# A convolution and Fourier block on one core: middle image rows first in the row stage, the last depthwise taps inside it, and other places for one inverse transform and four 1x1 chunks

**Profiler page.** How to read it: one execution, slowest core, us unless ns; L and a number is a source line. 1 busy time by engine, 2 the same in 40 slices (tenths; PEclk the granted TensorE clock), 3 DMA queues, 4 the chain that set the end, 5 groups by cost and what they waited for, 6 DMA issues and landing times.

```text
span 3723.5 us, 45716 instructions
## 1 busy us (share of the span) xinstructions
PE 3196.8 (86%) x17184; PEld 2336.6 (63%) x17184; DVE 2706.3 (73%) x3305; ACT 2007.5 (54%) x3251; POOL 479.0 (13%) x264
## 2 busy tenths in 40 slices
PE   5498988989988899888888889899898998989979
PEld 4257576565766657566575665757666585665738
DVE  5779586796857868587785867968578685786833
ACT  4554745556465564655537455464655546556352
POOL 0002021020200202011020210202012030120302
PEclk9699998999999999999999999999999999999999
DMA  4255656565655655656556565665556565566566
GB/s 137 60 184 187 198 177 196 170 198 181 193 172 178 195 190 187 192 181 189 185 179 190 190 196 171 192 188 189 173 181 195 179 198 175 171 201 193 181 180 193
DMA packets 539355, 676.38 MB, mean 182 GB/s; under 512 B 46944, under 2 KB 440320, under 8 KB 539136
## 3 DMA queue, kind: packets, MB, share of 16 engines
q1 hardware_dynamic: 539136, 673.46, 57.6%
HBM read 404.90 MB, written 268.44 MB: 181 GB/s over the span
## 4 chain that ended last, share of the span: by engine, by line
DVE 49%; PE 28%; ACT 13%; issue 5%; DMA 5%; SPq 0%; DVEq 0%; POOL 0%; ACTq 0%
DVE xr L965 30%; PE pslot L520 18%; DVE xs L1131 6%; DVE fxl L1117 4%; DVE fxl L952 3%; DMA cols<-rows_to_columns 3%; ACT staged L851 2%; PE pslot L714 2%; ACT pix L831 2%; DVE Z L1064 2%; ACT fxh L737 2%; DVE Z L1066 2%; DMA rows_to_columns<-staged 2%; PE pslot L601 2%; ACT eh L835 1%
## 5 line engine op out<-in xcount | busy, mean ns | idle before, releaser
L965 DVE SCALAR_TENSOR_TENSOR xr<-padded,dw_sb,xr 128x1024 f32<-128x1024 f32 x1024 | 1408.8, 1429 | 1.5
L505 POOL TENSOR_TENSOR xs<-xs,turned 128x512 f32<-128x512 f32 (+1 forms) x256 | 477.8, 1869 | 3236.1 <-ACT turned L825 3186.4
L952 DVE TENSOR_TENSOR fxl<-xs,fxh 128x1024 fp32r<-128x1024 f32 x256 | 307.9, 1222 | 419.4 <-ACT fxh L737 419.2
L737 ACT ACTIVATE fxh<-xs 128x1024 fp32r<-128x1024 f32 x256 | 269.5, 1061 | 327.9 <-PE pslot L520 327.9
L520 PE MATMUL pslot<-eh,wah 128*128 128x256 f32 (+1 forms) x1152 | 344.6, 299 | 114.6 <-DVE xs L1131 65.1
L520 PE MATMUL pslot<-fxh,wrh 128*128 128x512 f32 x1024 | 422.8, 413 | 22.5 <-DVE fxl L952 22.5
L520 PE MATMUL pslot<-fxh,pwh 128*128 128x512 f32 x1024 | 415.9, 406 | 8.6 <-DVE fxl L1117 8.6
L1131 DVE SCALAR_TENSOR_TENSOR xs<-pslot,po_b,xs 128x512 f32<-128x512 f32 x512 | 358.5, 739 | 85.1 <-PE pslot L520 85.1
L824 ACT ACTIVATE turned<-pslot 128x504 f32<-128x504 f32 (+1 forms) x256 | 147.2, 575 | 502.6 <-PE pslot L520 502.6
L520 PE MATMUL pslot<-fxl,wrh 128*128 128x512 f32 x1024 | 410.4, 401 | 0.0
L520 PE MATMUL pslot<-fxh,wrl 128*128 128x512 f32 x1024 | 409.2, 400 | 0.0
(11 more groups left out here) (104 smaller groups left out, 5187.8 us busy)
## 6 DMA issues: line engine op xcount, KB each, us to landing
xs<-in_x SPq DMA_DIRECT2D x128, 1024.0 KB, 7.3
xs<-in_x SPq DMA_DIRECT2D x480, 256.0 KB, 4.0
out_y<-xs SPq DMA_DIRECT2D x480, 256.0 KB, 2.8
rows_to_columns<-staged SPq DMA_DIRECT2D x256, 256.0 KB, 3.4
cols<-rows_to_columns SPq DMA_DIRECT2D x128, 512.0 KB, 5.2
columns_to_rows<-staged SPq DMA_DIRECT2D x128, 512.0 KB, 3.3
pix<-columns_to_rows SPq DMA_DIRECT2D x128, 512.0 KB, 4.8
xs<-in_x SPq DMA_DIRECT2D x32, 192.0 KB, 4.8
```

The source lines that it names most:

```text
L505: nc.gpsimd.tensor_tensor(own, own, turned[:, half, :, 0:S * n], ALU.add).then_inc(even_in[half][i % 2], 1)
L737: nc.scalar.activation(fxh[:, tiles, :], xs[:, k % 2, tiles, :], ACT.Copy).then_inc(x_high, 1)
L952: nc.vector.tensor_tensor(fxl[:, tiles, :], xs[:, k % 2, tiles, :], fxh[:, tiles, :].bitcast(F32), ALU.subtract).then_inc(x_low, 1)
L965: nc.vector.scalar_tensor_tensor(out=conv_out(t, j), in0=conv_view(t, j, tap), scalar=dw_sb[:, t, tap:tap + 1], in1=conv_out(t, j), op0=AL ...
```

**Old kernel.**

| | us |
|---|---|
| median of 3 executions | 3714.88 (3713.33 to 3719.87) |
| profiled execution, its own time | 3725.28 |
| its span in the trace | 3723.5 |
| TensorE matmuls busy | 3196.8 (86%) |
| TensorE weight loads busy | 2336.6 (63%) |
| VectorE busy | 2706.3 (73%) |
| ScalarE busy | 2007.5 (54%) |
| GpSimd busy | 479.0 (13%) |

**Reference program.**

```python
xr = einsum('bchw,oc->bohw', x, reduce_w) + reduce_b          # 512 -> 256 channels
xr = depthwise 3x3 conv(xr, dw_w) + dw_b                      # 'SAME'
xr = relu(batch_norm(xr))
fft_feat = fft2(xr, norm='ortho')
qkv = fft_feat.reshape(B, 8, 32, H * W)
qn = qkv / maximum(sqrt(sum(|qkv|^2)), 1e-12)
attn = softmax((qn @ qn^T * temperature).real)
out = ifft2((attn @ qkv.real), norm='ortho').real
g = sigmoid(relu(mean(xr) @ gate_w1.T + gate_b1) @ gate_w2.T + gate_b2)
fwm = ifft2(fft_feat * fft2(g * xr)).real
y = einsum('bchw,oc->bohw', concat([out, fwm]), post_w) + post_b + x
```

**Patch.** The row stage takes its groups in the order 4, 5, 6, 7, 0, 1, 2, 3 (`row_group`), and its first half waits only for the first three blocks of 16 rows. Six of the last block's taps move from the output stage to VectorE's row units 0, 1 and 2 (3, 2, 1), and the last block is rectified and squared on ScalarE inside the row stage. The even sums are cut into other blocks; the first two are made behind the first half of the last output piece. D4 of piece 1 goes right behind D4 of piece 0. Chunks 2 to 5 go behind column groups 0, 2, 4, 6 instead of 0, 1, 2, 4, and the taps in the column and output stages are dealt out anew. For the first image 15 taps go between the chunks.

```diff
--- before.py
+++ after.py
@@ -24,8 +24,11 @@
 CONV_ROWS = 16
 NCONV = S // CONV_ROWS
 CONV_OPS = len(TAPS) * 2
-CONV_EARLY = {("D2", 1): 4, ("D2", 2): 2, ("D2", 3): 3, ("D2", 4): 5, ("D2", 5): 2, ("D2", 6): 2, ("D2", 7): 2, ("A", 6): 5, ("A", 7): 3}
-CONV_PER_POST = [1, 3] + [1, 4] * 6 + [2, 0]
+CONV_EARLY = {("D2", 1): 3, ("D2", 2): 5, ("D2", 3): 2, ("D2", 4): 5, ("D2", 5): 2, ("D2", 6): 5, ("D2", 7): 1, ("A", 6): 3, ("A", 7): 2}
+CONV_PER_POST = [1, 2] + [1, 3] * 6 + [2, 1]
+ROW_TAPS = [3, 2, 1]
+LEAD_TAPS = {3: 3, 4: 3, 5: 3, 6: 3, 7: 3}
+MIDDLE = NCONV - 1
 PSLOTS = 3
 NST = 4
 SLOT_FREE = ("G", "G2", "E0", "E1")
@@ -37,6 +40,11 @@
         j = s // 2
         return (62 - 2 * j, 63 - 2 * j) if s % 2 else (2 * j + 1, 2 * j + 2)
     return (0, 31) if s == 30 else (32, 33)
+
+
+def row_group(p):
+
+    return (p + NG // 2) % NG
 
 
 def first_row(s):
@@ -133,14 +141,14 @@
             order.append(("G2", 0))
         if g >= 1:
             order.append(("D3", g - 1))
-        if g in (0, 1, 2, 4):
-            reduce_next({0: 2, 1: 3, 2: 4, 4: 5}[g])
+        if g % 2 == 0:
+            reduce_next(2 + g // 2)
         if g == 6:
             order.append(("W", 0))
     order += [("D2", 7), ("D3", 6), ("D3", 7)]
     reduce_next(6)
     reduce_next(7)
-    order += [("E0", 0), ("D4", 0), ("E1", 0), ("P0", 0), ("P1", 0), ("D4", 1)]
+    order += [("E0", 0), ("D4", 0), ("D4", 1), ("E1", 0), ("P0", 0), ("P1", 0)]
     for i in range(1, NG):
         order += [("E0", i), ("E1", i)]
         if i + 1 < NG:
@@ -341,8 +349,9 @@
         E_BLOCKS = 3 * CT
 
         def e_block(blk):
-            q = blk % 3
-            return (blk // 3, 1024 * q, 1024) if q < 2 else (blk // 3, 2048, S)
+
+            first, n = ((17, 16), (1, 16), (0, 1))[blk // CT]
+            return blk % CT, S * first, S * n
 
         XS_PER = 16 * (NCH // 2)
 
@@ -391,7 +400,7 @@
 
                 wait_emptied(sp, ("D1", g), b, last)
                 for h in range(2):
-                    sp.dma_start(scr1[2 * g + h].rearrange("s p c -> p s c"),
+                    sp.dma_start(scr1[2 * row_group(g) + h].rearrange("s p c -> p s c"),
                                  staged[S * h:S * (h + 1), g % NST].rearrange("p (s c) -> p s c", s=4)
                                  ).then_inc(written[g % NST], 16)
 
@@ -447,8 +456,8 @@
                     if g + 2 < NG:
                         wait_filled(sp, ("D2", g), b, last)
                         read_tiles(cols, columns, g + 2, cols_full)
-                    if 1 <= g < 4:
-                        next_x(g + 4)
+                    if g in (1, 3, 5):
+                        next_x(5 + g // 2)
                 write_columns(NG - 1, b, last)
                 wait_written(WR_PER, b)
                 read_tiles(back, spectra, 0, back_full)
@@ -657,12 +666,14 @@
                     elif kind == "T1":
 
                         if i == 0:
+                            pe.wait_ge(relu_done, MIDDLE * CT + NCONV * CT * b)
+                        if row_group(i) == NG - 1:
+                            pe.wait_ge(wrapped, 2 * (b + 1))
+                        if i == NG // 2:
                             pe.wait_ge(relu_done, NCONV * CT * (b + 1))
-                        if i == NG - 1:
-                            pe.wait_ge(wrapped, 2 * (b + 1))
                         k = begin(u)
                         for n in range(4):
-                            r = first_row(4 * i + n)
+                            r = first_row(4 * row_group(i) + n)
                             for t in range(CT):
                                 mm = nc.tensor.transpose(pslot[:, k, C * n + P * t:C * n + P * (t + 1)],
                                                          xr[:, t, r:r + 2, :].rearrange("p a w -> p (a w)"), ident[:])
@@ -673,14 +684,14 @@
 
                         wait_emptied(pe, ("D1", i), b, last)
                         mine = staged[:, i % NST].rearrange("p (s c) -> p s c", s=4)
-                        pairs = ((0, 1), (1, 0)) if i < NG - 1 else ((0, 1), (1, 0), (2, 2))
+                        pairs = ((0, 1), (1, 0)) if row_group(i) < NG - 1 else ((0, 1), (1, 0), (2, 2))
                         for t in range(CT):
                             part = slice(P * t, P * (t + 1))
                             for s, m in pairs:
                                 own = slice(S if s == 2 else 0, P)
                                 mm = nc.tensor.matmul(pgram[:, part], mine[own, s, part],
                                                       half_sq[own, i % 2, C * m + P * t:C * m + P * (t + 1)],
-                                                      start=(i == 0 and t == 0 and s == 0), stop=(s == 2),
+                                                      start=(i == 0 and t == 0 and s == 0), stop=(i == NG - 1 and s == 1),
                                                       skip_group_check=True)
                         if i == NG - 1:
                             mm.then_inc(gram_mm, 1)
@@ -766,7 +777,7 @@
                         if not (isinstance(base, int) and base + n == 0):
                             act.wait_ge(stats, n + 2 * base)
                         r = CONV_ROWS * j + 8 * half
-                        nc.scalar.activation(pgram[:].rearrange("p (h w) -> p h w", w=S), xr[:, t, r:r + 8, :],
+                        nc.scalar.activation(psmall[:].rearrange("p (h w) -> p h w", w=S), xr[:, t, r:r + 8, :],
                                              ACT.Square, accum_out=ssq[:, t, 2 * j + half:2 * j + half + 1]).then_inc(stats, 1)
 
             for half in range(2):
@@ -785,7 +796,7 @@
                 if k % 2 == 1:
                     centre(k // 2)
             act.wait_ge(prep_dve, 4)
-            for j in range(NCONV):
+            for j in range(MIDDLE):
                 relu(j, 0)
                 squares(j, 0)
 
@@ -829,18 +840,15 @@
                     if kind == "T1":
                         wait(u)
                         nc.scalar.activation(pix[:, i % 2], pslot[:, k, :], ACT.Copy).then_inc(emptied[k], 1)
-                        if i < E_BLOCKS:
-                            t, start, n = e_block(i)
-                            act.wait_ge(e_sum, 2 * (i + 1) + 2 * E_BLOCKS * b)
-                            nc.scalar.activation(eh[:, t, start:start + n], esum[:, i % 2, 0:n],
+                        for blk in {0: (0,), 1: (1,), 4: (2,), 5: (3,), 6: (4, 5)}.get(i, ()):
+                            t, start, n = e_block(blk)
+                            act.wait_ge(e_sum, 2 * (blk + 1) + 2 * E_BLOCKS * b)
+                            nc.scalar.activation(eh[:, t, start:start + n], esum[:, blk % 2, 0:n],
                                                  ACT.Copy).then_inc(e_high, 1)
-                        if i == 2 and not last:
+                        if i == 3 and not last:
                             next_full(0)
                             for half in range(2):
                                 split_high(0, half)
-                        if i == 6:
-                            act.wait_ge(small, small_at("tsq", b))
-                            nc.scalar.activation(nrm[:], tsq[:], ACT.Sqrt).then_inc(nrm_ready, 1)
                     elif kind == "D1":
 
                         wait(u)
@@ -850,7 +858,7 @@
                         spec = pslot[:, k, :].rearrange("p (a m c) -> p m a c", a=2, m=2)
                         nc.scalar.activation(staged[:, n % NST].rearrange("p (m a c) -> p m a c", m=2, a=2), spec, ACT.Copy)
                         mirror = half_sq[:, i % 2, :].rearrange("p (m c) -> p m c", m=3)
-                        if i < NG - 1:
+                        if row_group(i) < NG - 1:
                             nc.scalar.activation(mirror[:, 0:2, :], spec[:, 1, :, :], ACT.Copy,
                                                  scale=sign[:, 0:1]).then_inc(emptied[k], 1)
                         else:
@@ -858,6 +866,13 @@
                             nc.scalar.activation(mirror[S:P, 0, :], spec[S:P, 1, 1, :], ACT.Copy, scale=sign[S:P, 0:1])
                             nc.scalar.activation(mirror[S:P, 1:3, :], spec[S:P, :, 0, :], ACT.Copy,
                                                  scale=sign[S:P, 1:2]).then_inc(emptied[k], 1)
+                        if i == 1:
+                            relu(MIDDLE, CONV_OPS * NCONV * b)
+                        if i in (2, 3):
+                            squares(MIDDLE, NCONV * CT * b, [i - 2])
+                        if i == 6:
+                            act.wait_ge(small, small_at("tsq", b))
+                            nc.scalar.activation(nrm[:], tsq[:], ACT.Sqrt).then_inc(nrm_ready, 1)
                     elif kind == "CS":
 
                         act.wait_ge(gate_mm, 1 + 2 * b)
@@ -966,15 +981,44 @@
                                                scalar=dw_sb[:, t, tap:tap + 1], in1=conv_out(t, j),
                                                op0=ALU.mult, op1=ALU.add).then_inc(tapped, 1)
 
```

(76 more changed lines are left out.)

**Effect.** The edit cost 2.2% of the run time.

The changed kernel takes 3796.64 us (3794.3 to 3798.85, 4 executions) against 3714.5 us before: a ratio of 1.0218 with a 95% interval of 1.0199 to 1.0237, 82 us slower. The profiled execution's span went from 3723.5 to 3797.1 us.

What follows compares the result with a forecast made beforehand. Limits differed by stage: VectorE in output, ScalarE in row, TensorE with little idle time in column. About 5 us per image over 15 boundaries (75) plus 17 once took 3715 to about 3623; predicted 3625 us, 8 in 10 between 3575 and 3680.

Steps and rivals of the forecast that it cites:

- the later chunks: Column stage, where TensorE has little idle time: placing chunks later gives 0 to 2 us per image.
- the 7.2 us of idle time at the boundary: Image boundary: TensorE idles 7.2 us for the last rectification; middle rows let it begin at once, but the gain hardly survives.
- the last spectrum: Row stage, ScalarE's: the last spectrum comes 2 to 4 us later, measured from the end of TensorE's output work.
- ScalarE would stand for the six taps: Row stage: ScalarE stands in the last rectification until VectorE has done six moved taps, behind 3.3 us of moved sums.
- Six taps fewer: Output stage, VectorE-limited: 36 taps become 30, the 11.99 us repeat falls to about 10.8 or 11, 5 to 7 us per image.
- the earlier transform: Output stage: second inverse transform ahead of the first output fills a TensorE wait for VectorE, 1 to 2 us.
- The first image: Ahead of the first image TensorE waits 74.5 us for rectified rows; fifteen taps move under the chunks: 15 to 20 us, once.

**Why the prediction was wrong.**

The forecast was 3625 us and clearly faster; the kernel took 3796.6 us, 82 us slower than the 3714.5 us before. The direction was wrong.

**The main cause: the redealt column stage.** The forecast gave the later chunks 0 to 2 us of gain per image, because TensorE had little idle time there, and it had no term at all for the taps dealt out anew in this stage. Together they cost 5.5 us: the stage from the first D2 to the last D3 went from 64.5 to 70.0 us. With only this stage put back as it was, the changed kernel took 3719.2 us, where the kernel before, timed beside it, took 3725.1 (ratio 0.9983, 0.9964 to 1.0002); with only this stage changed, the kernel before took 3786.2 us, 61 us more than beside it.

The mechanism is one result that comes late. VectorE makes Z of column group 3, for which TensorE's transform back of that group waits. Ahead of it five taps (6.07 us) now stand instead of two, behind 4.6 us of Gram steps, and TensorE has a chunk of 5.8 us less to do before it gets there. It waits 6.11 us where it waited 1.30. Over images 2 to 15 that wait is 1.31 us with both lists old, 3.21 with only the chunks at their new places, 3.76 with only the taps dealt anew, and 5.61 with both, so each list makes about half of it. The kernel took 3760.0 us with the taps put back alone, and 3827.8 with the chunks put back alone, as five taps then hold the last transform back of the stage too.

The failed step was to judge this stage by TensorE's idle time and to leave VectorE's list out. The trace before had the warning, in stretches of the column stage (us, then busy PE, PEld, DVE, ACT, POOL, clock, DMA):

```profile
1800.00:1820.00 20.00, 18.70 (x79) 10.74 (x78) 19.06 (x44) 12.51 (x18) 0.00 (x0) 1.00 0.64 199
1820.00:1840.00 20.00, 16.34 (x59) 5.39 (x60) 18.56 (x20) 10.73 (x13) 0.00 (x0) 0.91 0.43 147
```

VectorE was busy for 19.06 and 18.56 of 20 us, so there was next to no room for more of its work in these last 40 us of the stage; its room, 13 of 26 us, lay ahead of them, before the first taps. The change adds three taps (3.7 us) between the first D2 and the last D3, and VectorE's busy time in one such stage went from 50.4 to 54.9 us. The Trainium skill (Perfetto Trace Analysis, Identifying the Most-Contended Engine and Optimization Strategy) says to take the engine with the highest occupancy, to look at its gaps within the stretch of interest for what they wait on, and that matmul busy share is not a good measure of how near TensorE is to its peak. This trace agrees on the first point only by stretch: VectorE was the fuller engine in both stretches above, but over the whole stage TensorE's matmuls were, 59.5 against 50.4 of 64.5 us.

**The clock took a part of it.** Behind the 6.11 us wait TensorE's granted clock was 0.50, and the next eight matmuls took 3.78 us instead of 1.99. Over the whole span 47 of the 74 us are longer matmuls. The forecast had no term for this. The Trainium skill (TensorE: Matmul & The Clock Gate, Part 1) describes it as a gate whose default is the throttled state and which activity releases; the trace agrees, with 0.50 right behind the idle stretch and 1.00 in the stretch from 2082 us on.

**The row stage: right in kind, too small in size.** Even without the column stage's loss the forecast would have missed: the changed kernel with the old column stage took 3719.2 us and not 3625. The forecast said that the 7.2 us of idle time at the boundary would be gained and more than spent, with the last spectrum 2 to 4 us later. It was 5.8 us later (36.3 to 42.1 us from the end of TensorE's output work to the last transpose). Its reason, that ScalarE would stand for the six taps, is only a part: with the six taps back in the output stage the row stage still took 39.9 us. Two more things are in the traces. ScalarE and the slots also wait for VectorE to finish the output itself: VectorE is busy without a gap in the first 17.3 us of the new row stage, so starting TensorE earlier gave VectorE no time. And 4.0 of the 5.8 us are longer matmuls, at a granted clock of 0.83 instead of 0.89, with only 1.8 us of new idle time. With the middle rows' sums moved behind VectorE's last output sum as well, the stage stayed at 40.0 us, ScalarE then waiting 5.4 us for the sums instead of 4.1. Which of these sets the length of the stage stays open.

**The output stage: the size was right, partly by luck.** Six taps fewer were to give 5 to 7 us and the earlier transform 1 to 2; first to last D4 went from 80.3 to 72.8, that is 7.5 us, and one repeat from 11.99 to 10.80 us, as forecast. But the split is another. With the six taps put back the stretch took 76.2 us, so they are worth 3.4 us there, and with the transform put back 73.6 us, so it is worth 0.8. In the kernel before only three of the seven steps from one D4 to the next took 11.99 or 12.0 us, not six. The remaining 3.3 us come in the first pieces and were gained with either of the two undone; no run isolates them.

**The earlier transform: wrong.** It was to give 1 to 2 us per image. It saves 0.8 us in the output and adds 1.7 us ahead of it, and with it put back the kernel took 3794.0 us against 3796.6, too near to be told apart. The forecast looked at the wait that it fills and not at the three PSUM slots that the units share in turn: by the code, the first even product now gets the slot of the last chunk and must wait until ScalarE has copied that chunk out.

**The first image: right in kind, a little large.** 15 to 20 us were expected, the last D1 of the first image came 11.3 us sooner (177.6 to 166.4 us). The first transpose started 32.9 us sooner, but the row stage of that image grew too.

The sum then is, per image, row +5.8, column +5.5, ahead of the output +1.7, output -7.5, round trip +0.3: +5.8 us, or 87 over fifteen images, less 11 for the first, 76 us, where the two spans differ by 74.

**What to carry to other kernels.**

When filler work is dealt out anew between the units of a stage, do not count it per stage but list, for each result that the limiting engine waits for, what now stands ahead of it in its maker's queue, and what the waiting engine has to do until then. Here three more taps of 1.2 us ahead of one result, and a chunk less for TensorE to do before it needs that result, each added about 2 us to the same wait, and the stage grew by 5.5 us per image. Read a stage in stretches, as the fuller engine can change within it. Where work is moved to an earlier start, ask which engine owned the slack; here VectorE was still busy with the output, and starting TensorE sooner gave it no time. A unit that moves by one place in a ring of buffers also moves every later unit's partner, so look for the new pairs before counting the gain. When an edit changes two lists, put each back alone: neither run by itself would have shown that both fed one wait.

**What the runs showed of the hardware.**

A wait of 6.11 us of TensorE was followed by a granted clock of 0.50, so that it cost 1.8 us more in the eight matmuls behind it; the 1.30 us wait of the kernel before was followed by matmuls at full length, 1.99 us. In images 2 to 15 of the kernel after this wait was 4.17 to 6.14 us, and the eight matmuls took 3.42 to 3.79 us each time. Waits of one length were not followed by one clock: in the run with the chunks alone put back, a wait of 3.76 us was followed by the eight matmuls in 1.99 us in one image, and a wait of 3.77 us by 3.78 us for the same eight in the next.

The same tap took one of two times. In the kernel after, 850 of the 1024 taps took 1.27 to 1.29 us and 174 took about 2.3 us, with none between. All 739 taps beside which GpSimd did nothing are among the short ones; of the 285 that overlap one of GpSimd's additions 111 were short too. Five in a row in the column stage took 6.07 us, and three in a row in the output stage 5.73 us. VectorE and GpSimd there:

```profile
1940.81 5.73 DVE L980 SCALAR_TENSOR_TENSOR xr<-padded,dw_sb,xr 128x1024 f32<-128x1024 f32 x3
```

```profile
1941.51 1.71 POOL L514 TENSOR_TENSOR xs<-xs,turned 128x512 f32<-128x512 f32 x1 [6.86 <-ACT turned L836]
1943.48 1.98 POOL L514 TENSOR_TENSOR xs<-xs,turned 128x512 f32<-128x512 f32 x1 [0.26 <-ACT turned L836]
```

The first of the three took 1.27 us, the two that GpSimd's additions reach into 2.30 and 2.32. That GpSimd's additions lengthen taps is what the overlap suggests; no run isolated it.
